# Matmuls of constants without a reader in TensorE's waits, at the end of the setup and in the attention's first two tiles

## The chip, the cores and the metric

The kernel runs on one core of one Trainium2 chip. The metric is the device time of one execution in microseconds, the median of several runs. Less is better.

## The reference

`reference()` computes two layers one after the other on `x`, 8 images of 64 channels and 64x64 pixels, f32. The first is an attention block. The second is a residual network of 3x3 convolutions in three steps. Cut to what matters:

```python
# first layer: group norm, 1x1 conv, attention over the batch at each pixel, gated MLP
xn = groupnorm(x) * gn_g + gn_b
t  = (ciw @ xn + cib).tokens() + pe            # 8 images x 4096 pixels x 64 channels
tn = layernorm(t)
q, k, v = heads(in_proj(tn @ wq.T + bq, tn @ wk.T + bk, tn @ wv.T + bv))   # 8 heads of 8
z  = softmax(q k / sqrt(8)) v                  # over the 8 images, for each pixel and head
t  = z @ wout.T + bout + t
m  = ((layernorm2(t) @ w1.T + b1) * gelu(t @ w2.T + b2)) @ w3.T + b3
x  = (cow @ (m + t)) + cob + x
# second layer
for _ in range(3):
    x = x + 1/3 * (conv3x3(relu(conv3x3(x, w1) + b1), w2) + b2)
return relu(x)
```

## The kernel before

The program has three blocks, each with its own instruction streams for the five engines, ordered by semaphores that are written out by hand. Between two blocks all engines wait for each other.

`setup_weights` loads weights and `x`, and folds weights on TensorE into the products that the attention uses. VectorE and ScalarE meanwhile gather the group norm's statistics of four pairs of images. VectorE's come in chunks of 512 pixels (`bn_stats`, L229, eight to a pair); every VectorE instruction of the setup goes through `link`, which counts it in `dve_done` and notes the count under a name (`at`). TensorE's `need(name)` waits for that count. At the end of the setup stands a chain: the last statistics give `means`; TensorE averages them over groups (L407); VectorE takes the variances (`wvar`); TensorE averages these (L410); VectorE and GpSimd make the scales `ga`, the offsets `gb` and the scaled weights `resT`; TensorE multiplies `gb` (L416); VectorE adds it into `tcol` (L314).

`attention_block` goes over 32 tiles of 128 pixels of all 8 images. Its five stages are pipelined: iteration t works on tile t and on up to four tiles before it, and `pe_iteration`, `act_iteration`, `dve_iteration` and `pool_iteration` list, engine by engine, the order of the steps. Of a new tile the steps are:

- `pe_t` (L543): the 1x1 convolution into the PSUM tile `q_ps`; it waits for the tile's load and until ScalarE has emptied `q_ps` (`raw_out`)
- `act_t` (L668): ScalarE copies it with a bias to `tt`
- `pe_qkv` (L555), group 0 and then group 1: the product of `tt` with `basis`, again into `q_ps`; group 1 waits until ScalarE has emptied `q_ps` of group 0
- `act_squares` (L678) and `act_raw` (L685) of each group: ScalarE takes the variances and copies q, k and v out
- `dve_var1` (L735) and `pool_rstd1` (L880): the reciprocal standard deviation
- `act_scale` (L693): eight scales on ScalarE; in ScalarE's list they stand one iteration later than `act_t` of the same tile and just ahead of `act_t` of the next one
- `pool_bias` (L740), `dve_p1` (L524): bias, and the products of q and k, in four pieces
- `pe_scores_t` (L566): TensorE transposes and adds the products, eight matmuls a piece, three pieces in one iteration and the fourth in the next; `act_scores_t` (L698) copies the result

An f32 matmul that isn't a transpose is two instructions in the trace, each with its own weight load. `ident` is the 128x128 unit matrix in `consts`, which holds 384 columns of constants.

`conv_steps` computes the three steps on VectorE's mixed rows with long matmuls (L1127, L1137).

The PSUM tiles of the change: `pt[5]` is a bank of the setup, last read by the copies that `COPIED[1]` counts; `b5` is a bank of the attention, first written by `pe_a` of tile 0 in iteration 4.

Of the kernel before, what the change touches and what calls it, by code (L numbers as in the profile page):

```python
# [16 lines left out]
PIX = HW * HW  # L17
TILE = 2 * HW
TILES = PIX // TILE
PAIRS = B // 2  # L20
# [21 lines left out]
def setup_weights(nc, d, top):  # L42

    with ExitStack() as ctx:
# [164 lines left out]
        def _(dve):  # L209
            n = [0]  # L210

            def link(ins, name=None):
                n[0] += 1
                ins.then_inc(dve_done, 1)
                dve.wait_ge(dve_done, n[0])
                if name:
                    at[name] = n[0]

            def gn_chunks():

                n = yield
                done = 0
                for p in DVE_PAIRS:
                    dve.wait_ge(xin[p], 16)
                    for q in range(8):
                        link(dve.bn_stats(st[:, q, :], xst[:, PIX * p + 512 * q:PIX * p + 512 * (q + 1)]))  # L229
                        if q == 7:  # L230
                            link(dve.bn_aggr(mv[:, p, :], st[:, :, :]))
                        done += 1
                        if done == n:
                            n, done = (yield), 0
                yield
# [115 lines left out]
        @block.tensor  # L351
        def _(pe):
            def need(name):
                pe.wait_ge(dve_done, at[name])

            def tap_transposes(k):
                pe.wait_ge(cw2_done, 2 * (k + 1))
                for ky in range(TAPS):
                    for kx in range(TAPS):
                        m = pe.transpose(pt[TAP_BANK[k][ky]][:, C * kx:C * (kx + 1)],  # L360
                                         cw2[k][:, TAPS * ky + kx, :, :].rearrange("p a b -> p (a b)"), ident[0:C, 0:C])
                m.then_inc(taps_mm, 1)

            pe.wait_ge(core_loaded, all_core)
            for t in range(3):
                m = pe.transpose(pt[0][0:C, C * t:C * (t + 1)], win[:, t, :], ident[0:C, 0:C])
            m.then_inc(pe_done, 1)
            pe.transpose(pt[1][:, 0:C], wout2[:, :, :].rearrange("p a b -> p (a b)"), ident[0:C, 0:C])
            pe.transpose(pt[1][:, 2 * C:3 * C], ciw2[:, :, :].rearrange("p a b -> p (a b)"), ident[0:C, 0:C])
            for m in range(2):  # L370
                pe.matmul(pt[1][C * m:C * m + C, 3 * C:3 * C + PAIRS], pen[:, :],
                          ident[0:B, 4 * m:4 * m + 4].rearrange("b (j e) -> b e j", e=2), start=True, stop=True)
            pe.transpose(pt[1][:, C:2 * C], cow2[:, :, :].rearrange("p a b -> p (a b)"),
                         ident[0:C, 0:C]).then_inc(pe_done, 1)
            pe.transpose(pt[2][:, 0:HID], w1n[:, :, :].rearrange("p a b -> p (a b)"), ident)
            pe.transpose(pt[2][:, HID:2 * HID], w2n[:, :, :].rearrange("p a b -> p (a b)"),
                         ident).then_inc(pe_done, 1)
            need("wiT")
            for t in range(3):
                m = pe.matmul(pt[3][0:C, C * t:C * (t + 1)], wqkv[:, t, :], wiT[:, t, :], start=True, stop=True)  # L380
            m.then_inc(pe_done, 1)
            need("rq")
            pe.matmul(pt[4][:, 0:3 * C], cen2x[:, :, :].rearrange("p a b -> p (a b)"), rqg[:, :],
                      start=True, stop=True).then_inc(pe_done, 1)

            pe.matmul(pt[5][:, 0:3 * C], reps[:, 0, :], rq[:, :], start=True, stop=False)
            for t in range(3):
                pe.matmul(pt[5][:, C * t:C * (t + 1)], reps[:, 1 + t, :], wiT[:, t, :], start=False, stop=False)
            pe.matmul(pt[5][:, 0:3 * C], ones1[:, :], binr[:, :], start=False, stop=True).then_inc(pe_done, 1)
            tap_transposes(0)  # L390
            need("bvrow")
            pe.matmul(pt[6][:, 8:9], bvrow[:, :, :].rearrange("p a b -> p (a b)"), ident[:, 0:1],
                      start=True, stop=True).then_inc(pe_done, 1)
            need("bvcol")
            pe.matmul(pt[6][:, 16:17], top["woutT"][:, :], bvcol[:, :], start=True, stop=True).then_inc(pe_done, 1)
            pe.wait_ge(convf_out, COPIED[0])
            tap_transposes(1)
            need("cowT")
            pe.wait_ge(rest_loaded, all_rest)
            pe.matmul(pt[1][:, 0:C], w3n[:, :], top["cowT"][0:C, :], start=True, stop=True).then_inc(pe_done, 1)  # L400
            need("w1raw")
            pe.matmul(pt[2][:, 0:1], cowrep[:, :, :].rearrange("p a b -> p (a b)"), vec[:, B3:B3 + 1],
                      start=True, stop=True)
            pe.matmul(pt[2][:, 8:9], w1raw[0:C, :], vec[:, LN2B:LN2B + 1], start=True, stop=True)\
                .then_inc(pe_done, 1)
            need("means")
            pe.matmul(pt[6][:, 0:PAIRS], group[:, :], means[:, :], start=True, stop=True).then_inc(pe_done, 1)  # L407
            need("wvar")
            pe.wait_ge(convf_out, COPIED[0])
            pe.matmul(pt[7][:, 0:PAIRS], group[:, :], wvar[:, :], start=True, stop=True).then_inc(pe_done, 1)  # L410
            need("gb")
            pe.wait_ge(convf_out, COPIED[1])
            for m in range(2):
                half = slice(C * m, C * m + C)
                for k in range(2):
                    mm = pe.matmul(pt[m][C * k:C * k + C, 0:2], ciwT[half, :], gb[half, 2 * k:2 * k + 2], start=True, stop=True)  # L416
            mm.then_inc(pe_done, 1)


def attention_block(nc, d, top):  # L420


    with ExitStack() as ctx:  # L423
# [102 lines left out]
        def p2_product(eng, k, b):  # L526

            js = slice(2 * b, 2 * b + 2)
            a = attn[:, :].rearrange("p (i h j) -> p j i h", i=B, h=HEADS)[:, js].unsqueeze(4)\
                .broadcast_to([P, 2, B, HEADS, HD])  # L530
            v = qkv[k][:, js, 2 * C:3 * C].rearrange("p j (h e) -> p j h e", h=HEADS).unsqueeze(2)\
                .broadcast_to([P, 2, B, HEADS, HD])
            out = prod2[:, js, :].rearrange("p j (i h e) -> p j i h e", i=B, h=HEADS)
            return eng.tensor_tensor(out, a, v, ALU.mult)  # L534

        def pe_t(pe, t, k):

            wait_loaded(pe, xa_in, t, k)
            wait(pe, raw_out[1], t)
            for j in range(2):  # L540
                for e in range(2):
                    for d in range(2):
                        m = pe.matmul(q_ps[half(d), e, 0, TILE * j:TILE * (j + 1)], top["resT"][half(e), 2 * d + j, half(e)],  # L543
                                      xa[k % 2][half(e), 2 * d + j, :], start=True, stop=True)
            m.then_inc(t_mm, 1)
# [358 lines left out]

        def pe_iteration(pe, t, k, tiles):
            if tiles[0]:
                pe_t(pe, t, k)
            if tiles[2]:
                pe_scores_t(pe, t - 2, 3)
            if tiles[3]:  # L910
                pe_av(pe, t - 3, 0)
                pe_av(pe, t - 3, 1)
            if tiles[2]:
                pe_scores(pe, t - 2)
            if tiles[3]:
                pe_av(pe, t - 3, 2)
            if tiles[4]:
                pe_rstd2(pe, t - 4)
            if tiles[3]:
                pe_av(pe, t - 3, 3)  # L920
            if tiles[0]:
                pe_qkv(pe, t, k, 0)
            if tiles[3]:
                pe_z1(pe, t - 3)
            if tiles[4]:
                pe_a(pe, t - 4)
            if tiles[3]:
                pe_center(pe, t - 3, (k - 3) % RING)
            if tiles[0]:
                pe_qkv(pe, t, k, 1)  # L930
            if tiles[3]:
                pe_g(pe, t - 3, (k - 3) % RING)
            if tiles[4]:
                pe_out(pe, t - 4, 0)
                pe_out(pe, t - 4, 1)
            if tiles[1]:
                pe_scores_t(pe, t - 1, 0)
                pe_scores_t(pe, t - 1, 1)
            if tiles[3]:
                pe_var2(pe, t - 3)  # L940
            if tiles[1]:
                pe_scores_t(pe, t - 1, 2)
            if tiles[4]:
                pe_cow(pe, t - 4, (k - 4) % RING)
# [555 lines left out]
```

## Time and profile before

| | us |
|---|---|
| runs | 1147.93, 1145.34, 1148.26 |
| median | 1147.93 |
| the profiled execution | 1145.88 |
| its span, first to last instruction | 1144.1 |
| setup (first L543 begins) | to 44.40 |
| attention (first L1127 begins) | to 605.43 |
| conv steps | to the end |

All rows are of that one profiled execution. Times in it are counted from the first instruction. The page gives busy shares over the whole span, in which the start is a small part; the start is read from the instructions in order of time, where the idle time before an instruction and what ended it stand in brackets. PE is TensorE's matmuls, PEld its weight loads, ACT is ScalarE, DVE VectorE and POOL GpSimd.

### The profile page before, as it was taken

The page shows a single profiled execution, that of the slowest core. Times are in us where ns is not written, and L with a number is a line of the kernel's source. Part 1 is how long each engine was busy: PE and PEld are TensorE (multiplying, and loading weights), DVE is VectorE, ACT ScalarE, POOL GpSimd, SP SyncE. Part 2 cuts the span into 40 slices and gives each one's busy share as a digit, 9 for nine tenths or more (in the row PEclk, how much of TensorE's full clock was granted, in tenths as well). Part 3 has the DMA queues.
Part 4 walks back from the last instruction along what each step waited for, and adds up shares of the span by engine and source line. Part 5 has one row for each costly group of instructions (what it writes and reads, how often), then busy time and mean ns, then how long its engine had stood idle before and what let it go on. Part 6 is the DMA issues. An engine that isn't in the chain of part 4 may idle for free. (4 is left out here: it accounts for less than half of the span.)

```text
span 1144.1 us, 21014 instructions
## 1 busy us (share of the span) xinstructions
PE 1074.3 (94%) x7238; PEld 603.3 (53%) x7238; DVE 1039.7 (91%) x1475; ACT 651.9 (57%) x1525; POOL 510.6 (45%) x422
## 2 busy tenths in 40 slices
PE   4279999999999999999979999999999999999995
PEld 3156787777777777777643333333333333333331
DVE  5459999999999999999976999999999999999996
ACT  4567889888988898888642233253233232342332
POOL 5134555455544554455342435335344344444440
PEclk9999999999999999999998999999999999999998
DMA  8110111111111111110000000030001200030003
GB/s 303 51 37 20 38 34 34 29 38 34 33 29 39 38 29 29 38 38 11 19 20 1 1 1 1 1 75 1 1 1 25 50 1 1 1 74 1 1 1 74
DMA packets 87544, 35.83 MB, mean 31 GB/s; under 512 B 70209, under 2 KB 86850, under 8 KB 86930
## 3 DMA queue, kind: packets, MB, share of 16 engines
q1 hardware_dynamic: 85634, 33.81, 11.1%
q8 instruction: 61, 1.00, 0.4%
q10 hardware_dynamic: 1040, 0.35, 0.1%
q0 software_dynamic: 768, 0.33, 0.1%
q14 instruction: 41, 0.34, 0.1%
HBM read 26.09 MB, written 8.39 MB: 30 GB/s over the span
## 5 line engine op out<-in xcount | busy, mean ns | idle before, releaser
L1145 ACT ACTIVATE y<-acc,cols 128x1024 f32<-128x1024 f32 x96 | 110.2, 1207 | 267.3 <-PE acc L1137 267.3
L1127 PE MATMUL acc<-mixed_h,cwp 128*128 128x512 f32 x384 | 177.6, 605 | 0.0
L1127 PE MATMUL acc<-early,cwp 128*128 128x512 f32 x384 | 176.1, 607 | 1.5 <-PEq L423 1.5
L880 POOL TENSOR_TENSOR rstd<-var,half 128x8 f32<-128x8 f32 x32 | 80.7, 2522 | 216.4 <-DVE var L735 216.4
L1428 POOL TENSOR_TENSOR early<-xs 128x256 f32<-128x256 f32 x95 | 77.0, 810 | 160.2 <-DVE xs L1176 160.2
L1153 DVE TENSOR_TENSOR y<-y,acc 128x512 f32<-128x512 f32 x192 | 119.9, 682 | 22.0 <-ACT y L1145 21.8
L566 PE MATMUL cb<-consts,early 128*128 128x128 f32 x1024 | 133.6, 280 | 0.0
L1161 DVE TENSOR_TENSOR y<-y,acc 128x512 f32<-128x512 f32 x192 | 124.4, 684 | 8.7 <-PE acc L1137 6.7
L585 PE MATMUL cb<-consts,prod 128*128 128x128 f32 x1024 | 128.2, 273 | 2.8 <-DVE prod L534 2.1
L1127 PEld LDWEIGHTS acc<-early,cwp 128*128 128x128 f32 x384 | 70.6, 191 | 106.4 <-issue 93.8
L1127 PEld LDWEIGHTS acc<-mixed_h,cwp 128*128 128x128 f32 x384 | 69.0, 189 | 107.9 <-issue 107.9
L566 PEld LDWEIGHTS cb<-consts,early 128*128 128x128 f32 x1024 | 114.6, 144 | 18.8 <-issue 18.1
L524 DVE TENSOR_TENSOR early<-early 128x1024 f32<-128x1024 f32 x96 | 116.6, 1219 | 7.4 <-POOL early L740 7.1
L534 DVE TENSOR_TENSOR prod<-attn,early 128x1024 f32<-128x1024 f32 x96 | 116.8, 1241 | 0.8
L585 PEld LDWEIGHTS cb<-consts,prod 128*128 128x128 f32 x1024 | 114.6, 141 | 4.5 <-DVE prod L534 3.4
L1168 ACT ACTIVATE h<-y 128x512 f32<-128x512 f32 x96 | 55.0, 625 | 90.2 <-DVE y L1161 89.2
L887 POOL TENSOR_TENSOR rstd<-var,half 128x8 f32<-128x8 f32 x32 | 80.6, 2520 | 53.7 <-DVE var L799 53.7
L1428 POOL TENSOR_TENSOR mixed_h<-h 128x256 f32<-128x256 f32 x48 | 37.4, 780 | 134.3 <-ACT h L1168 134.3
L1137 PE MATMUL acc<-mixed_h,cwp 64*64 64x512 f32 x768 | 93.5, 602 | 0.0
L1137 PE MATMUL acc<-early,cwp 64*64 64x512 f32 x768 | 90.7, 598 | 0.0
L555 PE MATMUL q_ps<-basis,tt 64*128 64x256 f32 x512 | 76.4, 418 | 11.3 <-ACT tt L668 5.9
L1421 DVE TENSOR_TENSOR early<-xs 128x512 f32<-128x512 f32 x96 | 83.7, 912 | 0.8
(182 smaller groups left out, 1863.0 us busy)
## 6 DMA issues: line engine op xcount, KB each, us to landing
xs<-in_x SPq DMA_DIRECT2D x4, 2048.0 KB, 16.5
xa<-in_x SPq DMA_DIRECT2D x32, 256.0 KB, 2.7
xr<-in_x SPq DMA_DIRECT2D x64, 128.0 KB, 2.9
out_y<-xs SPq DMA_DIRECT2D x32, 256.0 KB, 4.7
cw<-in_L_conv_w POOLq DMA_DIRECT2D x2, 144.0 KB, 4.1
consts<-in_consts ACTq DMA_DIRECT2D x1, 192.0 KB
group<-in_consts SPq DMA_DIRECT2D x1, 64.0 KB
w1n<-in_L_conv_w ACTq DMA_DIRECT2D x1, 64.0 KB
```

Source lines behind the costliest of these rows:

```text
L524: return eng.tensor_tensor(out, q, kk, ALU.mult)
L534: return eng.tensor_tensor(out, a, v, ALU.mult)
L566: m = pe.matmul(b2[:, P * b:P * (b + 1)], prod1[:, e, P * b:P * (b + 1)], ident, start=(e == 0), stop=(e == HD - 1), is_transpose=True)
L585: m = pe.matmul(b4[:, TILE * p:TILE * (p + 1)], prod2[:, j, P * p:P * (p + 1)], ident, start=(j == 0 and p == 0), stop=(j == B - 1 and p = ...
L880: pool.tensor_tensor(rstd1[:, :], var1[:, :], top["half"][:, :], ALU.pow).then_inc(rstd1_done, 1)
L1127: pe.matmul(psum[PSUM_PAIR[v, q, j]][i][:, :, :], weights(v, i, j).rearrange("p n o -> p (n o)"), mixed[v][i][:, s0:s0 + WIDE, j, :], star ...
L1137: m = pe.matmul(psum[PSUM_PAIR[v, q, j]][i][out, :, :], edge_weights(v, i, j)[rows, :], mixed[v][i][rows, s0 + near:s0 + near + WIDE, j, : ...
L1145: act.activation(pairs(y[i][q][:, :, :]), m1, ACT.Identity, bias=cols[:, (6, 8)[v]:(7, 9)[v]]).then_inc(m1_out[i][q], 1)
L1153: m = dve.tensor_tensor(even_odd, even_odd, psum[PSUM_PAIR[v, q, 3]][i][:, :, :], op)
L1161: dve.tensor_tensor(even_odd, even_odd, psum[PSUM_PAIR[v, q, j]][i][:, :, :], ALU.add).then_inc(y_done[i][q][j], 1)
L1421: eng.tensor_tensor(r, column_pairs(x[:, :, 0:HW]), column_pairs(x[:, :, 2:2 + HW]), ALU.subtract).then_inc(done[c], 1)
L1428: eng.tensor_tensor(r[:, :, 2, :], even_odd[:, 0], even_odd[:, 1], ALU.add)
```

## The change

Two helpers called `keep_running` issue f32 matmuls of `ident` by the first 256 columns of `consts` into a PSUM bank that nobody reads at the time. In the setup they write `pt[5]`: three after a new wait (for VectorE's fifth chunk of the last pair, named `nearly`, and for the copies out of `pt[5]`) and ahead of the `means` product; two after the `wvar` product; one after the `gb` products. In the attention they write `b5`, in the iterations 0 and 1 alone: 0 and 2 ahead of `pe_t`, 2 and 6 after it, and 2 and 2 after `pe_qkv` of group 0. That is 20 matmuls. Nothing else is moved or removed, and no other engine's instructions change.

```diff
--- before.py
+++ after.py
@@ -226,7 +226,8 @@
                     for q in range(8):
-                        link(dve.bn_stats(st[:, q, :], xst[:, PIX * p + 512 * q:PIX * p + 512 * (q + 1)]))
+                        link(dve.bn_stats(st[:, q, :], xst[:, PIX * p + 512 * q:PIX * p + 512 * (q + 1)]),
+                             "nearly" if (p, q) == (PAIRS - 1, 4) else None)
@@ -353,6 +354,11 @@
+            def keep_running(times):
+
+                for _ in range(times):
+                    pe.matmul(pt[5][:, 0:2 * P], ident, top["consts"][:, 0:2 * P], start=True, stop=True)
+
@@ -403,11 +409,15 @@
                 .then_inc(pe_done, 1)
+            need("nearly")
+            pe.wait_ge(convf_out, COPIED[1])
+            keep_running(3)
             need("means")
             pe.matmul(pt[6][:, 0:PAIRS], group[:, :], means[:, :], start=True, stop=True).then_inc(pe_done, 1)
             need("wvar")
             pe.wait_ge(convf_out, COPIED[0])
             pe.matmul(pt[7][:, 0:PAIRS], group[:, :], wvar[:, :], start=True, stop=True).then_inc(pe_done, 1)
+            keep_running(2)
             need("gb")
@@ -415,6 +425,7 @@
             mm.then_inc(pe_done, 1)
+            keep_running(1)
@@ -533,6 +544,11 @@
+        def keep_running(pe, times):
+
+            for _ in range(times):
+                pe.matmul(b5[:, 0:2 * P], ident, top["consts"][:, 0:2 * P], start=True, stop=True)
+
@@ -904,7 +920,11 @@
             if tiles[0]:
+                if t < 2:
+                    keep_running(pe, (0, 2)[t])
                 pe_t(pe, t, k)
+                if t < 2:
+                    keep_running(pe, (2, 6)[t])
@@ -920,6 +940,8 @@
             if tiles[0]:
                 pe_qkv(pe, t, k, 0)
+                if t < 2:
+                    keep_running(pe, 2)
```

## Rows read from the trace of the kernel before

**Rows 1.** The page, part 1: busy time, share of the span, instructions.
```profile
PE 1074.3 (94%) x7238; PEld 603.3 (53%) x7238; DVE 1039.7 (91%) x1475; ACT 651.9 (57%) x1525; POOL 510.6 (45%) x422
```

**Rows 2.** TensorE in order of time: start, us, what, [idle before and its releaser].
```profile
44.40 1.13 PE L543 MATMUL q_ps<-xa,resT 64*64 64x128 f32 x16 [1.39 <-PEq L44]
46.87 2.08 PE L555 MATMUL q_ps<-basis,tt 64*128 64x256 f32 x8 [1.34 <-ACT tt L668]
50.75 2.08 PE L555 MATMUL q_ps<-basis,tt 64*128 64x256 f32 x8 [1.81 <-ACT early L685]
54.64 1.13 PE L543 MATMUL q_ps<-xa,resT 64*64 64x128 f32 x16 [1.81 <-ACT early L685]
59.85 2.08 PE L555 MATMUL q_ps<-basis,tt 64*128 64x256 f32 x8 [4.08 <-ACT tt L668]
63.74 2.08 PE L555 MATMUL q_ps<-basis,tt 64*128 64x256 f32 x8 [1.81 <-ACT early L685]
65.74 4.70 PE L566 MATMUL cb<-consts,early 128*128 128x128 f32 x24
70.38 0.67 PE L543 MATMUL q_ps<-xa,resT 64*64 64x128 f32 x16
...
74.22 1.13 PE L555 MATMUL q_ps<-basis,tt 64*128 64x256 f32 x8 [0.45 <-ACT tt L668]
77.17 1.13 PE L555 MATMUL q_ps<-basis,tt 64*128 64x256 f32 x8 [1.81 <-ACT early L685]
78.23 2.84 PE L566 MATMUL cb<-consts,early 128*128 128x128 f32 x24
```

**Rows 3.** TensorE in two stretches: length, busy (instructions), granted clock, DMA share, GB/s.
```profile
44.00:70.00 26.00, 14.76 (x86) 1.00 0.07 21
...
598.50:608.50 10.00, 6.98 (x24) 0.51 0.00 0
```

**Rows 4.** TensorE in order of time, end of the attention, start of the conv.
```profile
593.79 0.66 PE L657 MATMUL b<-z,cowT 64*64 64x256 f32 x8
...
602.80 1.13 PE L657 MATMUL b<-z,cowT 64*64 64x256 f32 x8
605.43 8.83 PE L1127 MATMUL acc<-early,cwp 128*128 128x512 f32 x16 [1.49 <-PEq L423]
```

**Rows 5.** TensorE in two half microseconds, columns as in rows 3.
```profile
608.50:609.00 0.50, 0.50 (x2) 0.59 0.00 0
609.00:609.50 0.50, 0.50 (x3) 1.00 0.00 0
```

**Rows 6.** Weight loads of L1127 in order of time.
```profile
607.27 0.33 PEld L1127 LDWEIGHTS acc<-early,cwp 128*128 128x128 f32 x1 [0.52 <-issue]
608.12 0.33 PEld L1127 LDWEIGHTS acc<-early,cwp 128*128 128x128 f32 x1 [0.52 <-issue]
```

**Rows 7.** The page, part 5: one group of L1127; busy us, mean ns, idle before.
```profile
L1127 PE MATMUL acc<-mixed_h,cwp 128*128 128x512 f32 x384 | 177.6, 605 | 0.0
```

**Rows 8.** All engines in order of time, end of the setup.
```profile
35.66 2.15 DVE L229 BATCH_NORM_STATS2 st<-xs 128x6 f32<-128x512 f32 x3
...
38.48 0.59 PE L407 MATMUL pset<-means,group 128*128 128x4 f32 x2 [9.99 <-DVE means L288]
...
39.79 0.59 PE L410 MATMUL pset<-wvar,group 128*128 128x4 f32 x2 [0.72 <-DVE wvar L295]
...
42.62 0.39 PE L416 MATMUL pset<-gb,ciwT 64*64 64x2 f32 x8 [2.24 <-DVE gb L307]
...
43.50 0.35 DVE L314 TENSOR_TENSOR tcol<-pset,pet 128x2 f32<-128x2 f32 x2
```

**Rows 9.** ScalarE and VectorE in order of time, tiles 0 and 1.
```profile
55.83 2.87 ACT L693 ACTIVATE early<-early,rstd 128x192 f32<-128x192 f32 x8 [1.33 <-POOL rstd L880]
58.60 1.10 ACT L668 ACTIVATE tt<-q_ps,tcol 128x128 f32<-128x128 f32 x4
...
66.87 0.17 DVE L735 TENSOR_SCALAR var<-sumsq 128x8 f32<-128x8 f32 x1 [2.22 <-issue]
```

## The prediction

> **What bounds the kernel now.** I read the page's busy shares first, then TensorE's instructions in order of time from the end of the setup, then what the other engines do between them. Over the span TensorE is 94% busy [rows 1], but the first tenth is another regime: there one tile's steps form a single chain, and the engine stands still between them. The chain of tile 0 is: `pe_t` (44.40) -> ScalarE's `tt` copy -> `pe_qkv` group 0 (46.87) -> ScalarE's squares and raw copy -> `pe_qkv` group 1 (50.75) -> squares -> `var1` -> GpSimd's power -> ScalarE's eight scales -> `tt` of tile 1 -> `pe_qkv` of tile 1 (59.85 and 63.74). TensorE's idle before each names its releaser: `tt`, or the raw copy L685 [rows 2]. On this chain the length of a matmul group counts in full.
>
> Those lengths are the point. The same eight matmul instructions of L555 take 2.08 us four times, at 46.87 to 63.74, and 1.13 us at 74.22 and 77.17; the sixteen of L543 take 1.13 us twice and then 0.67 [rows 2]. The change of pace lies inside the train of 24 transposes that begins at 65.74: it took 4.70 us, the same train at 78.23 took 2.84 [rows 2]. A factor of 1.7 to 1.84 with no change of shape looks like TensorE's two clock levels, 1.2 and 2.4 GHz. The granted-clock column contradicts this: it reads 1.00 from 44 to 70 us [rows 3]. But where the column does read 0.51, at 598.5 to 608.5 [rows 3], L657 takes 1.13 us instead of 0.66 [rows 4], a ratio of 1.71, as with L543. I go by the durations: the engine starts at 1.2 GHz, and the column has no record of it. The Trainium skill ("TensorE: Matmul & The Clock Gate", Part 1, "Seeing it yourself") says that recorded clock events have been unreliable on trn2 and want a cross-check. By the column alone there would be nothing to gain; that is a rival below.
>
> What the engine did before the rises: it ran without a break from 63.74 until the rise somewhere in the train of 65.74 [rows 2], and from 605.43 [rows 4] until the column rose at 608.5 to 609 [rows 5]. Two groups of 2.08 us with 1.8 us of idle on either side (46.87 and 50.75) brought no rise. After a rise, an idle of 1.81 us before 77.17 did not lose it [rows 2].
>
> **The change part by part.** All edits put f32 matmuls of 128x128 by 256 columns into TensorE's queue, 20 in all, which nobody reads. Each is two instructions, as f32 matmuls are here. Price of one: at the low clock the weight loads of L1127, one per instruction of 512 columns, follow each other at 0.85 us (607.27 to 608.12) [rows 6], so one of 256 columns is half of that and a matmul 0.85 us. At the high clock 384 instructions of L1127 are 177.6 us [rows 7], 0.46 each and 0.46 us per added matmul. Both are estimates from those rows, since no such matmul is in the trace. Fetching the 40 extra matmul instructions beside 7238 [rows 1] I cost at nothing.
>
> *Setup, 3 matmuls before the `means` product.* They start at `nearly`, the fifth of the last eight statistics. The last three begin at 35.66 and `means` releases L407 at 38.48 [rows 8]. 3 x 0.85 = 2.55 us, so they end at 38.2: cover of 0.25 us. If it fails, L407 is late by that excess, and DVE's whole chain to `gb` with it. Taken: 0, bounds 0 to 0.3.
>
> *Setup, 2 after the `wvar` product.* L410 ends at 40.38 and L416 waits until 42.62 for DVE and GpSimd [rows 8]: 1.70 us in a gap of 2.24. Cost 0. *1 after L416.* L416 ends at 43.01; DVE's last step ends at 43.85, and the attention starts behind both [rows 8]. At the low clock the matmul ends at 43.86, plus its way out: 0 to 0.2; at the high clock 0. If the clock is already up, L407 and L410 (0.59 us each) gain something too; taken 0, bounded by 0.2 each, a third of their length.
>
> *Tile 0: 2 after `pe_t`, 2 after `pe_qkv` group 0.* The gaps are 45.53 to 46.87 (1.34 us) and 48.95 to 50.75 (1.80) [rows 2]. At the high clock 0.92 us fits into both. At the low clock 1.70 overruns the first by 0.36, and fits the second with 0.1 to spare.
>
> *Tile 1: 2 before `pe_t`, 6 after it, 2 after `pe_qkv` group 0.* `pe_t` of tile 1 is off the chain: `tt` of tile 1 starts at 58.60, behind the scales, while that `pe_t` ends at 55.77 [rows 2, 9]. Six matmuls are 2.8 us at the high clock, against 4.08 of gap; at the low clock 5.1, an overrun of 1.0. The last pair has 1.81 us again.
>
> *What is gained.* If the clock is up at 44.4 and stays up: `pe_t` of tile 0 saves 1.13 - 0.67 = 0.46 us, and four `pe_qkv` groups save 2.08 - 1.13 = 0.95 each: 0.46 + 3.80 = 4.26 us. The faster train of 24 transposes saves nothing itself: ScalarE's copy of it waits for the scales of tile 1, which hang on the fourth `pe_qkv` group. With the fills, the longest idle left on TensorE between 44 and 65 is about 1.8 us, so I expect no fall.
>
> *What is late next.* VectorE's products of tile 0 wait for the scales of tile 0, which move by only 0.46 + 2 x 0.95 = 2.36. VectorE idled 2.22 us before `var1` of tile 1 [rows 9]; it now needs 4.26 - 2.36 = 1.90 of that, so 0.3 remains, and the whole gain could not pass 4.58 there. From that `var1` on, VectorE, GpSimd and ScalarE hang on each other as before, so I carry the shift to the end undiminished. Sum: -4.3 us; bounds -3.9 (0.2 at the block's end, 0.2 at `means`) and -4.6.
>
> Against the profiled execution (1145.88 us, span 1144.1) that is 1141.6. The median of the three runs is 1147.93, 2.05 above it, and the runs range over 2.9 us, which I can't attribute; since the changed kernel will be a median too, I predict 1147.93 - 4.3 = 1143.6.
>
> **Rivals.**
> 1. *The clock comes up late.* From 35.7 to 44 TensorE would still have breaks: around L407 and L410, before L416, and 0.5 us at the block boundary. Neither rise in the trace came behind such breaks; both came inside unbroken work. If these breaks keep it low, the unbroken stretch is `pe_t`, two fills, `pe_qkv`, two fills, 44.4 to 50.9, and the rise lies somewhere in it. Then the first `pe_qkv` starts 0.36 late and gains between nothing and 0.95, and three save 2.85: 2.5 to 3.4, taken 2.8, 1145.1 us. The Trainium skill (same page, Part 1, "What's actually happening") says that the point of the rise differs from run to run of one kernel. Row by row I can't exclude either; the fills make TensorE's stretch from 35.7 on far denser than anything before 63.74, which speaks for the early rise.
> 2. *The clock does not come up at all before the transposes* (the slow groups have another cause, as the column says, or such matmuls don't raise it). Then the fills cost their low-clock price: 0.36 before the first `pe_qkv`, 1.0 behind `pe_t` of tile 1, 0 to 0.2 at the block's end: +1.4 to +1.6 us, 1149.4, slower than before. It decides at 0.67 us per matmul in the first gap (1.34 / 2) and 0.68 in the second (4.08 / 6): above it the fills are on the path. Against it stands L657's ratio at the recorded low level.
> 3. *The gain is lost behind the start.* The low clock at 598.5 to 608.5 is another place where time comes and goes: conv matmul instructions take 0.85 us there instead of 0.46. Ten microseconds more of it would cost 10 x (1 - 0.46 / 0.85) = 4.6 us, the whole gain: about 1147.9. Nothing ties it to the change.
>
> **How the numbers follow.** A measurement of this kernel can tell about 0.3%, 3.4 us, from no change, and the forecast is just beyond it. Chances: the forecast 0.55, rival 1 0.30, rival 2 0.05, rival 3 0.10. With the spread of the runs, the forecast shows as faster by over 0.3% three times in four, rival 1 three in ten, the other two never: 0.41 + 0.09 = 0.50 faster. Slower is half of rival 2 and a tenth of rival 3: 0.04. Same is the rest, 0.46. The range: the forecast's -4.6 from the median is 1143.3, from the lowest run (1145.34) 1140.7; I take 1141.0 below. Above, rival 1's weakest (-2.5) is 1145.4, and a part of rival 3 takes it to 1146.6. All that ends slower than before is left out.
>
> **What would show it.** Right: L555 at 1.13 us and L543 at 0.67 from tile 0 on; the first transposes of tile 0 near 61.5 instead of 65.74; `var1` of tile 1 near 62.6 with nearly no idle before it. Rival 1: the first L555 group still near 2 us, starting at 47.2, and the later three at 1.13. Rival 2: all four at 2.08, and `pe_qkv` of tile 1 waiting on TensorE's own queue instead of on `tt`. Rival 3: the start moved by 4 us and the conv's first L1127 not. The prediction is wrong if the start moves and VectorE's first products take the slack, or if L407 starts after 38.7.

## The result, and the profile after

| | before | changed |
|---|---|---|
| median, us | 1147.42 | 1144.92 |
| lowest to highest | 1144.27 to 1149.84 | 1142.15 to 1146.84 |
| ratio to before, 95% interval | | 0.9977, 0.9968 to 0.9986 |
| the profiled execution | 1145.88 | 1145.16 |
| its span | 1144.1 | 1143.4 |

The change saves about 2.6 us (0.0023 x 1147.4), with an interval of 1.6 to 3.7. The forecast was 4.3. Between the two profiled executions the difference is only 0.7. That has two reasons: that of the kernel before lies 1.54 us under the median of its runs and that of the changed kernel 0.24 above its own, and the trace of the changed kernel shows a part of the gain lost again. Below is TensorE in order of time, as in [rows 2] and [rows 8]; L360 and L550 are the added matmuls, L559 is `pe_t`, L571 `pe_qkv`, L582 the transposes, L591 `pe_scores`.

```profile
35.88 2.93 PE L360 MATMUL pset<-consts 128*128 128x256 f32 x6 [7.49 <-DVE st L229]
38.67 0.59 PE L416 MATMUL pset<-means,group 128*128 128x4 f32 x2
...
43.12 1.22 PE L360 MATMUL pset<-consts 128*128 128x256 f32 x2
44.64 1.13 PE L559 MATMUL q_ps<-xa,resT 64*64 64x128 f32 x16 [0.30 <-PEq L44]
45.70 2.07 PE L550 MATMUL b<-consts 128*128 128x256 f32 x4
47.71 1.43 PE L571 MATMUL q_ps<-basis,tt 64*128 64x256 f32 x8
49.07 1.13 PE L550 MATMUL b<-consts 128*128 128x256 f32 x4
50.96 1.14 PE L571 MATMUL q_ps<-basis,tt 64*128 64x256 f32 x8 [0.77 <-ACT early L701]
...
59.13 1.13 PE L571 MATMUL q_ps<-basis,tt 64*128 64x256 f32 x8 [1.76 <-ACT tt L684]
...
62.08 1.14 PE L571 MATMUL q_ps<-basis,tt 64*128 64x256 f32 x8 [0.75 <-ACT early L701]
63.14 2.84 PE L582 MATMUL cb<-consts,early 128*128 128x128 f32 x24
...
70.51 0.66 PE L591 MATMUL zb<-consts,scoresT 128*128 128x128 f32 x4 [2.91 <-ACT scoresT L714]
71.62 1.52 PE L571 MATMUL q_ps<-basis,tt 64*128 64x256 f32 x8 [0.45 <-ACT tt L684]
74.95 2.08 PE L571 MATMUL q_ps<-basis,tt 64*128 64x256 f32 x8 [1.81 <-ACT early L701]
```

Three things are to be seen. `pe_t` of tile 0 and the added matmuls around it are still at the low pace, and the first `pe_qkv` group starts 3.07 us behind `pe_t` instead of 2.47; it took 1.43, between the 2.08 and 1.13 of the two levels, so the clock rose inside it, at about 48 us (an estimate from that length). The three groups behind it take 1.13. And after the transposes TensorE now waits 2.91 us for ScalarE (1.05 in the kernel before), and both groups of tile 2, at 71.62 and 74.95, are slow again; they were fast before [rows 2]. The wait ends as far behind the end of the fourth `pe_qkv` group as before, 7.29 us against 7.30; it is 1.86 us longer because the 24 transposes ahead of it took 1.86 less. The kernel before, at this wait and at `var1` of tile 2 (VectorE):

```profile
73.12 0.66 PE L575 MATMUL zb<-consts,scoresT 128*128 128x128 f32 x4 [1.05 <-ACT scoresT L698]
...
79.35 0.17 DVE L735 TENSOR_SCALAR var<-sumsq 128x8 f32<-128x8 f32 x1
```

The granted clock of half microseconds, columns as in [rows 3], tells the same of the second event, now that it has a change to record:

```profile
72.00:72.50 0.50, 0.50 (x7) 0.74 0.00 0
72.50:73.00 0.50, 0.50 (x4) 0.50 0.00 0
...
78.50:79.00 0.50, 0.50 (x4) 0.50 0.00 0
79.00:79.50 0.50, 0.50 (x6) 0.93 0.00 0
```

VectorE's `var1` of tiles 1 and 2 in order of time, changed kernel ([rows 9] has tile 1 before):

```profile
64.27 0.17 DVE L751 TENSOR_SCALAR var<-sumsq 128x8 f32<-128x8 f32 x1 [0.34 <-issue]
...
78.08 0.17 DVE L751 TENSOR_SCALAR var<-sumsq 128x8 f32<-128x8 f32 x1 [1.39 <-issue]
```

Tile 1's now comes with 0.34 us of idle before it, 2.22 before. Measured from the first `pe_t` of each trace, the fourth `pe_qkv` group ends after 18.58 us (21.42 before), a gain of 2.84. `var1` of tile 2 stands at 33.44 (34.95 before), a gain of 1.51: 1.33 are gone, which are the two slow groups of tile 2 (1.52 - 1.13 + 2.08 - 1.13 = 1.34). What is left stays for all the tiles behind; the whole start lies 0.24 later than before, 0.19 of it already at `means`, so the lead at the last tile's steps is 1.27. There the clock falls, as before, but sooner: the matmuls of the last tile in order of time, first two of the kernel before, to be read with [rows 4], then the changed kernel.

```profile
596.51 0.66 PE L628 MATMUL cb<-consts,rrep 128*128 128x128 f32 x4 [2.06 <-ACT rrep L728]
597.95 1.42 PE L637 MATMUL b<-tn,w1T 64*128 64x512 f32 x4 [0.78 <-DVE tn L805]
```

```profile
595.24 1.12 PE L644 MATMUL cb<-consts,rrep 128*128 128x128 f32 x4 [2.06 <-ACT rrep L744]
597.14 2.08 PE L653 MATMUL b<-tn,w1T 64*128 64x512 f32 x4 [0.78 <-DVE tn L821]
...
602.65 1.13 PE L673 MATMUL b<-z,cowT 64*64 64x256 f32 x8
605.27 8.52 PE L1149 MATMUL acc<-early,cwp 128*128 128x512 f32 x16 [1.49 <-PEq L434]
```

The conv starts at 605.27, 0.16 ahead of before: another 1.1 us of the lead is lost in this place in this execution, and 0.3 comes back in the first sixteen conv matmul instructions (8.52 against 8.83).

### The profile page after: what moved, and what is told of

The parts are those of the page before. It is cut to its first block and busy times, and to the rows that moved or that the text cites. A ratio compares the mean times of both kernels' runs of the same rounds, so it can differ in the third digit from the quotient of the medians.

```text
span 1143.4 us, 21095 instructions
## 1 busy us (share of the span) xinstructions
PE 1085.0 (95%) x7278; PEld 610.2 (53%) x7278; DVE 1039.8 (91%) x1475; ACT 652.6 (57%) x1525; POOL 510.6 (45%) x422
## 5 line engine op out<-in xcount | busy, mean ns | idle before, releaser
L582 PE MATMUL cb<-consts,early 128*128 128x128 f32 x1024 | 132.7, 278 | 0.0
L582 PEld LDWEIGHTS cb<-consts,early 128*128 128x128 f32 x1024 | 113.7, 144 | 18.8 <-issue 17.7
L756 POOL TENSOR_TENSOR early<-early,brep 128x1024 f32<-128x1024 f32 x24 | 79.4, 3307 | 9.0 <-ACT early L709 9.0
```

What stands on the lines that cost most here:

```text
L582: m = pe.matmul(b2[:, P * b:P * (b + 1)], prod1[:, e, P * b:P * (b + 1)], ident, start=(e == 0), stop=(e == HD - 1), is_transpose=True)
```

## The experiments

The times are medians; each ratio is to the kernel before, run beside it, whose median was 1146.24 beside e1 to e4, 1146.67 beside e5 to e8 and 1147.36 beside e9 and e10; so rows are compared by their ratios. "Start" is the time from the first `pe_t` to the end of the fourth `pe_qkv` group, and to `var1` of tile 2, in the one profiled execution.

| | us | spread of the runs | ratio, 95% interval | start |
|---|---|---|---|---|
| before | 1147.42 | 1144.27 to 1149.84 | | 21.42, 34.95 |
| changed | 1144.92 | 1142.15 to 1146.84 | 0.9977, 0.9968 to 0.9986 | 18.58, 33.44 |
| e1 attention's part alone | 1145.41 | 1143.18 to 1147.55 | 0.9989, 0.9979 to 0.9999 | 19.21, 34.64 |
| e2 setup's part alone | 1146.72 | 1144.29 to 1149.02 | 1.0001, 0.9991 to 1.0011 | 21.44, 36.87 |
| e3 held behind the transposes | 1143.67 | 1142.11 to 1144.95 | 0.9973, 0.9962 to 0.9984 | 18.73, 32.27 |
| e4 denser setup | 1144.15 | 1142.29 to 1146.06 | 0.9977, 0.9969 to 0.9986 | 18.50, 32.04 |
| e5 changed, again | 1145.84 | 1141.93 to 1146.78 | 0.9987, 0.9976 to 0.9999 | 19.20, 34.62 |
| e6 twelve for six | 1146.39 | 1144.44 to 1147.02 | 0.9993, 0.9983 to 1.0002 | 19.98, 34.47 |
| e7 end of the attention alone | 1142.58 | 1142.00 to 1143.98 | 0.9968, 0.9956 to 0.9979 | as before |
| e8 all gaps | 1138.09 | 1138.02 to 1138.48 | 0.9928, 0.9914 to 0.9941 | 17.18, 30.71 |
| e9 e8 without the end | 1142.51 | 1142.46 to 1143.09 | 0.9961, 0.9947 to 0.9974 | 17.19, 30.71 |
| e10 e8 without the six | 1138.98 | 1138.71 to 1139.76 | 0.9931, 0.9919 to 0.9943 | 18.11, 31.65 |

### e1 and e2: which part brings the gain

e1 takes the setup's three lines out, e2 the attention's three calls:

```diff
# e1
-            need("nearly")
-            pe.wait_ge(convf_out, COPIED[1])
-            keep_running(3)
...
-            keep_running(2)
...
-            keep_running(1)
# e2
-                if t < 2:
-                    keep_running(pe, (0, 2)[t])
...
-                if t < 2:
-                    keep_running(pe, (2, 6)[t])
...
-                if t < 2:
-                    keep_running(pe, 2)
```

> The changed kernel without its six matmuls in the setup; the fourteen of the attention stay. Theory A (the setup's fills bring nothing by themselves, the clock rises inside the unbroken stretch that the attention's fills make): the rise comes between 48 and 51 us, the first pe_qkv group takes 1.4 to 2.1 us, the other three of tiles 0 and 1 1.13 each, and the time from the first pe_t to the end of the fourth pe_qkv group is 18.4 to 19.4 us (21.42 before, 18.58 with the whole change); total about 2 to 3 us under the kernel before, as with the whole change. Rival B (the setup's fills do bring the rise forward): the rise comes one or two groups later, 19.5 to 20.5 us for that stretch, total within 1 us of the kernel before.

> The changed kernel without its fourteen matmuls in the attention; the six of the setup stay. Theory A: nothing rises before the transposes of tile 0; all four pe_qkv groups take 2.08, the stretch from the first pe_t to the end of the fourth group is 21.4 us as before, total within 0.5 us of the kernel before. Rival B: if the setup's fills are enough for a rise, the first groups take 1.13, and the stretch shrinks by 0.5 to 4 us, with the clock falling again in the waits of 1.8 to 4.1 us.

e1's first `pe_qkv` group took 2.08 and the next three 1.13 or 1.14; the fourth ended at 19.21 us, inside theory A's range and 0.63 later than in the changed kernel's first trace. Its total, 0.9989, is 1.3 us under before, less than the 2 to 3 expected; its trace also has the fall, from 70.2 on, and both groups of tile 2 at 2.08. In e2 all four groups took 2.08, as theory A had it, and the total is that of before. Its trace shows more: TensorE in order of time from the transposes on.

```profile
65.76 3.33 PE L582 MATMUL cb<-consts,early 128*128 128x128 f32 x24
...
73.13 0.66 PE L591 MATMUL zb<-consts,scoresT 128*128 128x128 f32 x4 [2.41 <-ACT scoresT L714]
74.23 2.08 PE L571 MATMUL q_ps<-basis,tt 64*128 64x256 f32 x8 [0.45 <-ACT tt L684]
```

The rise came sooner inside the transposes (3.33 us for the train instead of 4.70 [rows 2]), the wait behind them grew to 2.41, and the clock fell: `var1` of tile 2 came at 36.87, 1.9 us later than before. In this trace an earlier rise that helps nothing on the chain cost time behind it. That the six matmuls made the rise earlier is not shown: e7, which has no added matmul before the end of the attention, took 4.34 for the same train. So the setup's six bring nothing by themselves; whether they add anything to the attention's fourteen can't be told from the totals (0.9989 without them, 0.9977 and 0.9987 with them).

### e3: is the fall behind the transposes what gives time back

```diff
+            if t == 2:
+                keep_running(pe, 5)
             if tiles[2]:
                 pe_scores(pe, t - 2)
...
-                if t < 2:
+                if t < 3:
                     keep_running(pe, 2)
```

> The changed kernel plus five such matmuls of constants ahead of pe_scores of tile 0 (iteration 2, where the changed kernel idles 2.91 us) and two behind the first pe_qkv group of tile 2. Theory A (the faster transposes lengthen the idle before pe_scores, the clock falls there, and that gives 1.34 us back): no fall at 72 us, both pe_qkv groups of tile 2 take 1.13 us instead of 1.52 and 2.08, var1 of tile 2 stands 32.1 us behind the first pe_t instead of 33.44 (34.95 before), total about 1.3 us under the changed kernel, some 4 us under the kernel before. Rival B (VectorE's or ScalarE's chain is the limit there, the slow groups are beside it): the groups are fast, var1 of tile 2 stays at 33.4, total as with the change.

TensorE in order of time, e3:

```profile
67.59 2.32 PE L550 MATMUL b<-consts 128*128 128x256 f32 x10
70.67 0.66 PE L591 MATMUL zb<-consts,scoresT 128*128 128x128 f32 x4 [0.76 <-ACT scoresT L714]
71.77 1.14 PE L571 MATMUL q_ps<-basis,tt 64*128 64x256 f32 x8 [0.45 <-ACT tt L684]
72.83 1.13 PE L550 MATMUL b<-consts 128*128 128x256 f32 x4
74.72 1.13 PE L571 MATMUL q_ps<-basis,tt 64*128 64x256 f32 x8 [0.75 <-ACT early L701]
```

No fall, both groups fast, and `var1` of tile 2 at 32.27 (32.1 expected by theory A, 33.4 by B). In the profile the mechanism is as theory A has it. The other traces bear it out: of the five with the wait of 2.9 us left open (the changed kernel, e1, e4, e5, e6) four show the fall, of the four with it filled (e3, e8, e9, e10) none. The fall isn't always inside that wait: it came there in e1 and e5 (70.2 and 70.0 us), 1.7 us behind its end in the changed kernel, and 2.1 behind it in e6 (74.0), as the first group of tile 2 ended. The four also fill the next wait, of 1.81 us between the two groups of tile 2, so what each is worth is not separated; with a first wait of 1.05 and 1.41 us (the kernel before and e7) the open second one brought no fall. In the total, 0.9973 against 0.9977 and 0.9987 for the changed kernel, the step is too small to be separated from the spread.

### e4 and e5: when does the clock rise, and is it the same each time

e4 makes the setup denser; e5 is the changed kernel once more.

```diff
-                             "nearly" if (p, q) == (PAIRS - 1, 4) else None)
+                             {(PAIRS - 1, 0): "first", (PAIRS - 1, 4): "nearly"}.get((p, q)))
...
-            need("nearly")
+            need("first")
             pe.wait_ge(convf_out, COPIED[1])
+            keep_running(4)
+            need("nearly")
             keep_running(3)
             need("means")
...
+            keep_running(1)
             need("wvar")
...
-            keep_running(2)
+            keep_running(3)
             need("gb")
```

> The changed kernel with a denser setup: four such matmuls from the last pair's first chunk of statistics on, ahead of the three at the fifth; one more between the means and wvar products and three instead of two behind the wvar product. Theory A (the breaks of the setup keep the clock low until the attention): with a nearly unbroken run from 32.9 us on the clock rises before 44 us, pe_t of tile 0 takes 0.67 instead of 1.13 and the first pe_qkv group 1.13 instead of 1.43 to 2.08 and starts without an overrun: the stretch from the first pe_t to the end of the fourth pe_qkv group is 17.2 us instead of 18.58, total 1.3 us under the changed kernel if the clock then holds. Rival B (rises come only inside pe_qkv or transposes): rise at 48 us as before, overruns of the longer trains in the setup of 0.1 to 0.5 us, total 0 to 0.5 us above the changed kernel.

> The changed kernel itself once more, for a second trace. Theory A (where the clock rises and falls differs between executions of one kernel): the rise lies elsewhere between 45 and 51 us, and the fall at 72 us is absent or stands elsewhere; without a fall var1 of tile 2 is 32.1 us behind the first pe_t instead of 33.44. Rival B (the order of the instructions fixes it): rise at 48 and fall at 72 us as in the first trace, 33.4.

e4's TensorE in order of time (L418 the `means` product, L562 `pe_t`, L553 added, L574 `pe_qkv`):

```profile
32.96 5.85 PE L360 MATMUL pset<-consts 128*128 128x256 f32 x14 [4.30 <-DVE st L229]
38.67 0.39 PE L418 MATMUL pset<-means,group 128*128 128x4 f32 x2
...
44.25 0.67 PE L562 MATMUL q_ps<-xa,resT 64*64 64x128 f32 x16 [0.86 <-PEq L44]
44.85 1.96 PE L553 MATMUL b<-consts 128*128 128x256 f32 x4
46.74 1.94 PE L574 MATMUL q_ps<-basis,tt 64*128 64x256 f32 x8
```

The `means` product took 0.39 instead of 0.59 [rows 8] and `pe_t` 0.67: the clock was up at 38.7, as theory A expected. Then it fell: the granted clock is 0.51 in 45.0 to 45.5, behind a stretch in which TensorE waited 0.25, 0.84 and 0.86 us between short pieces of work. The first group was slow again, and the start ended at 18.50, not 17.2; the total is the changed kernel's, 0.9977. Theory A was half right; what it left out is that an early rise can be lost before the `pe_qkv` groups use it.

e5's TensorE in order of time, the `wvar` product, `pe_t`, then `pe_scores` and tile 2:

```profile
39.74 0.39 PE L419 MATMUL pset<-wvar,group 128*128 128x4 f32 x2 [0.71 <-DVE wvar L296]
...
44.15 1.13 PE L559 MATMUL q_ps<-xa,resT 64*64 64x128 f32 x16 [0.40 <-PEq L44]
...
70.65 1.12 PE L591 MATMUL zb<-consts,scoresT 128*128 128x128 f32 x4 [2.90 <-ACT scoresT L714]
71.75 2.08 PE L571 MATMUL q_ps<-basis,tt 64*128 64x256 f32 x8
```

In this execution of the same instructions the clock was up at 39.7, fell within 42.5 to 43.0 (granted 0.69), rose again at 49.5, and fell at 70 instead of 72.2. The start was 0.62 longer than in the first trace. Theory A holds: the order of the instructions doesn't fix where the clock moves. The Trainium skill ("TensorE: Matmul & The Clock Gate", Part 1, "What's actually happening") says the same of the rise: it differs from run to run of one kernel. These two traces agree: one rise at 48 us, against one before 39.7 and another at 49.5.

### e6: what a matmul too many costs

```diff
-                    keep_running(pe, (2, 6)[t])
+                    keep_running(pe, (2, 12)[t])
```

> The changed kernel with twelve instead of six matmuls behind pe_t of tile 1. Priced at 0.44 to 0.46 us each at the high clock they end at 60.0 to 60.3 us where tt is ready for the third pe_qkv group at 59.1. Theory A (matmuls of constants beyond the wait are on the chain in full): that group starts 0.9 to 1.2 us later against the group before it, and everything behind follows: total 1 us above the changed kernel. Rival B (slack behind it, on VectorE, takes it up): the group is late, var1 of tile 2 and the total stay.

TensorE in order of time, the twelve and the third `pe_qkv` group:

```profile
55.17 5.45 PE L550 MATMUL b<-consts 128*128 128x256 f32 x24
60.55 1.13 PE L571 MATMUL q_ps<-basis,tt 64*128 64x256 f32 x8
```

Twelve took 5.4 us until the next group started, 0.45 each, as priced. The group started 8.92 us behind the second one's start, 8.17 in the changed kernel: 0.75 late, a little less than the 0.9 to 1.2 expected. The ratio 0.9993 is 0.7 us behind e5's in the same comparison, with intervals that overlap. So matmuls beyond the wait delay the group behind them, as theory A has it; how much of that reaches the end the runs can't separate.

### e7: the end of the attention

The edit against the kernel before, without the helper, which here takes the bank to write as one more argument:

```diff
+            last = t == TILES + 3
+            if last:
+                for g in range(2):
+                    wait(pe, raw_out[g], TILES)
+                keep_running(pe, 3, q_ps[:, 0, 0, :])
             if tiles[4]:
                 pe_rstd2(pe, t - 4)
+            if last:
+                keep_running(pe, 1, q_ps[:, 0, 0, :])
...
                 pe_a(pe, t - 4)
+            if last:
+                keep_running(pe, 2, q_ps[:, 0, 0, :])
...
                 pe_cow(pe, t - 4, (k - 4) % RING)
+            if last:
+                keep_running(pe, 2, q_ps[:, 0, 0, :])
```

> The kernel before with no matmul of the change, but with eight matmuls of the same kind in TensorE's last waits of the attention, into q_ps, which nobody uses by then: three ahead of the last pe_rstd2, one behind it, two behind the last pe_a, two behind the last pe_cow. Theory A (the clock falls in these waits, and the last steps and the first conv matmuls pay for it): pe_a takes 1.13 instead of 1.42 to 2.08, pe_out 1.08 instead of 1.97, pe_cow 0.66 instead of 1.13, the first sixteen conv matmul instructions 7.1 instead of 8.83; total 3 us under the kernel before. Rival B (VectorE's mixing, which the conv waits for, takes its place): the groups are fast, the total within 1 us of the kernel before.

TensorE in order of time at the end of the attention, e7 (compare [rows 4]):

```profile
598.17 1.13 PE L648 MATMUL b<-tn,w1T 64*128 64x512 f32 x4 [0.35 <-DVE tn L816]
...
601.85 0.66 PE L668 MATMUL b<-z,cowT 64*64 64x256 f32 x8
...
604.02 7.10 PE L1149 MATMUL acc<-early,cwp 128*128 128x512 f32 x16 [0.45 <-PEq L429]
```

Theory A, at its numbers: `pe_cow` 0.66, the first sixteen conv matmul instructions 7.10. The ratio 0.9968 is 3.7 us, with eight matmuls in one place; the changed kernel's 2.6 us have an interval that overlaps it.

### e8, e9 and e10: all of it together, and what each part is worth

e8 is the changed kernel with e3's, e4's and e7's edits, with four instead of e4's three ahead of `need("gb")` and two instead of one behind the `gb` products. e9 is e8 without e7's edit. e10 is e8 with one call changed:

```diff
-                    keep_running(pe, (2, 6)[t])
+                    keep_running(pe, (2, 0)[t])
```

> The changed kernel with the denser setup (four matmuls from the first chunk on, three from the fifth, one, four, two), the matmuls ahead of pe_scores of tile 0 and behind the first group of tile 2, and those at the end of the attention. Theory A (three places, each worth its slow matmuls): first pe_t to var1 of tile 2 in 30.8 us (34.95 before), the end of the attention without slow groups; total 7 us under the kernel before (4.2 at the start, 3 at the end), ratio 0.994. Rival B (a fall or a full queue in the setup takes one of them back): ratio 0.996 to 0.998.

> The kernel of e8 without its eight matmuls at the end of the attention. Theory A (start and end are separate gains that add up): first pe_t to var1 of tile 2 in 30.7 us as in e8, 4.2 us under the kernel before; the end pays as before; total 3.5 to 4.5 us under the kernel before, ratio 0.9963, and the runs spread over 1 to 3 us again, since the fall at the end lies differently in each. Rival B (the end's matmuls take a gain that the start had not lost, or the start's shift is lost by 600 us): total within 2 us of the kernel before.

> The kernel of e8 without the six matmuls behind pe_t of tile 1, so that TensorE idles some 4.6 us ahead of the third pe_qkv group. Theory A (the clock falls in that wait): third and fourth pe_qkv groups 2.08 us instead of 1.13, the rise inside the transposes behind them; total 1.9 us above e8, and the hold of the clock behind it in some executions lost. Rival B (the wait of 4 us does no harm, the six are idle work): the groups stay at 1.13, total as e8.

TensorE in order of time, e8: `pe_t`, the first group, the second group of tile 2, the conv's start.

```profile
44.16 0.67 PE L562 MATMUL q_ps<-xa,resT 64*64 64x128 f32 x16 [0.43 <-PEq L44]
...
46.17 1.13 PE L574 MATMUL q_ps<-basis,tt 64*128 64x256 f32 x8 [0.28 <-ACT tt L687]
...
72.68 1.14 PE L574 MATMUL q_ps<-basis,tt 64*128 64x256 f32 x8 [0.75 <-ACT early L704]
...
599.32 7.10 PE L1165 MATMUL acc<-early,cwp 128*128 128x512 f32 x16 [0.45 <-PEq L437]
```

Now every group is fast. The start is 17.18 and 30.71 us: the fourth group 4.24 us sooner than before, the forecast's 4.26, and `var1` of tile 2 4.24 sooner, undiminished. The total is 1138.1, ratio 0.9928, 8.3 us under the kernel before. e9, the start alone, gives 0.9961, e7, the end alone, 0.9968; their product is 0.9929, so the two gains add up, as far as the intervals can tell. In e9 one expectation missed: the runs spread over 0.6 us, not 1 to 3.

e10's row for the third group, and the granted clock in the wait ahead of it:

```profile
57.27 2.08 PE L574 MATMUL q_ps<-basis,tt 64*128 64x256 f32 x8 [4.54 <-ACT tt L687]
```

```profile
53.50:54.00 0.50, 0.00 (x0) 0.81 0.10 33
54.00:54.50 0.50, 0.00 (x0) 0.50 0.74 210
```

The clock fell in the wait of 4.54 us. The third group took 2.08, but the clock rose again inside the two matmuls behind it, and the fourth took 1.13, where theory A expected 2.08 for both. The cost is 0.94 us at `var1` of tile 2 (31.65 against 30.71). So in this trace the six are worth one slow group, not two. In the total it is not separated: the ratios, 0.9931 and 0.9928, differ by 0.3 us with intervals that overlap.

## Why the prediction was right or wrong

The sign and the place were right, and 1144.92 lies in the range of 1141.0 to 1146.6. The gain was not: 4.3 us was the forecast, 2.6 (1.6 to 3.7) and, in e5, 1.5 (0.1 to 2.7) came of it. The median came nearer to 1143.6 than that by luck: over nineteen runs the kernel before has 1147.42, not the 1147.93 of the three that the forecast counts from. At the start rival 1 (late rise) is what happened: 2.84 and 2.22 us at the fourth group in the two traces, where it had 2.5 to 3.4. That its 2.8 is near the measured 2.6 is luck in part, since both traces lose 1.33 and 1.89 of it again by `var1` of tile 2, which neither the forecast nor a rival had.

- *That the durations and not the granted-clock column tell the level at the start*: right. The groups went from 2.08 to 1.13 with nothing but matmuls of constants around them, and rival 2 is out; e10 leaves six of them out and has a group of 2.08 again. Where the column has recorded a change, it agrees with the durations (72 to 79 us). The Trainium skill's warning ("TensorE: Matmul & The Clock Gate", Part 1, "Seeing it yourself") fits this case: the column reads 1.00 over the groups of 2.08 us [rows 3].
- *That the groups lie on the chain with their full length*: right. The lengths of the first trace give 0.65 + 3 x 0.95 for the four groups, less 0.60 for the late start of the first: 2.90 us, and 2.84 was measured. All fast steps gave 4.24 in e8 (forecast 4.26).
- *That the clock would be up at 44.4 and stay up*: the step that failed. In the first trace, in e1, e3 and e6 `pe_t` and the first group saw a low clock; in e4 and e5 the rise did come before 40, but the clock was lost again between 42.5 and 45.5. So with six matmuls in the setup the first group began at a low clock in each of the five traces, e2's among them, and with twelve in e4 too; with fourteen, in e8, e9 and e10, it was fast in all three. That the waits left between them make the difference is the likely reading; no run tests it apart.
- *"I expect no fall"*: failed too. I had looked for idle time between 44 and 65 us alone, and had written that the faster train of transposes "saves nothing itself". It does something worse: it ends sooner while ScalarE's work sets the end of the wait, which grew from 1.05 to 2.91 us. The fall that followed gave back 1.33 us in the first trace. e3 fills it, and the next wait of 1.81 us, and has no fall. It does not come each time: e4 has the same 2.91 and kept its clock.
- *The overrun in the first gap*, priced at 0.36 at the low clock, measured 0.60 (3.07 against 2.47 us from `pe_t` to the first group): I had priced two added matmuls at 1.70 by the pace at which they follow each other; the next group starts only 2.01 behind their start. What makes the 0.31 more was not tested. At the high clock the price of 0.46 was right (0.45 each in e6's twelve).
- *Setup costs nothing*: right. The `means` product started at 38.67, and DVE's statistics, which release it, were 0.20 later in this trace by themselves. Block end: 0.05.
- *VectorE's 0.3 us to spare*: right, 0.34 in the trace, and 0.34 in e8, where all four groups are fast.
- *Rival 3, a gain lost at the end of the attention*: the low clock there took 1.1 us more in the first trace up to the conv's start. I had said that nothing ties it to the change. That stays open with one trace of the kernel before: from the last tile's L628 to the second long group of L1127 it has 21.27 us, the eight other traces without e7's matmuls 22.08 to 22.97, and e7 and e8 17.92 and 17.93. And e7 shows that this place is worth about as much as the whole change (0.9968 against 0.9977).

## What to carry to other kernels

Where a step is on a chain of waits, look up the duration of one instruction form at different times; here a factor of 1.7 to 1.84 without a change of shape was the clock, though the recorded clock read 1.00 at the start. Matmuls of constants in the waits gave the time back, but the gain is only there while the clock stays up until the last step of the chain, so the waits that the faster steps open must be counted as well, and every wait filled to somewhat less than its length (price 0.45 us for an f32 128x128x256 here). Look for the other waits of the same kind: the end of the attention gave about as much with eight matmuls (0.9968) as the start with twenty (0.9977, and 0.9961 once its waits were filled in e9).

## What the runs showed that was not expected

The spread of the runs shrank with the clock's falls. The kernel before ranges over 5.6 us and the changed one over 4.7 (nineteen executions each), e7 over 2.0 (six), e9 over 0.6 and e8 over 0.5 (five each). The mean granted clock that each run records points the same way: of the 60 runs of the kernel before beside e1 to e10, the nineteen at 0.993 took 1144.4 to 1146.2 us, the four at 0.986 took 1148.6 to 1149.5. So the clock's falls look like the greater part of this kernel's spread. e8 also adds work and shifts what is behind it, and which of the places makes how much was not separated.

A faster stretch can cost time. e2 rose sooner than the kernel before, in work that was on no chain, and lost 1.9 us at `var1` of tile 2 in its trace, since the clock fell at the end of the longer wait behind it (granted 0.65 in 73.5 to 74.0). The kernel before probably has such executions too: its own trace, without the fall, has a mean granted clock of 0.993, e2's has 0.986, and both stand among its runs. No trace shows one, but e2's total (1.0001) fits: then the 1.9 us are not a price of its six matmuls.
